# A transformer sandwich on eight cores: first weight pair in two transfers, a one-number ScalarE copy, and new step orders in the opening

## What was changed

The first pair of weights is loaded by two transfers of 128x512 numbers, the second with a semaphore of its own, which the split of the second half waits on. ScalarE gets a step `table.0`, a copy of one number; it stands in the order behind `norm.1`, ahead of `xhi.0.0`. The constants step `const.0` is now ScalarE's first step, ahead of the issue of the bias transfer (`brow.0`), and ScalarE's `bias.0`, which was second, comes behind `xhi.0.0`. The orders of all five engines differ in the opening (steps behind it are the same and in the same order):

```diff
 SP_ORDER
-x.0 x.1 w.0.0 w.1.0 w.2.0 w.3.0 w.4.0 w.5.0 w.6.0 w.7.0 w.8.0 w.10.0 w.11.0 w.9.0
+x.0 x.1 w.0.1 w.0.2 w.1.0 w.2.0 w.3.0 w.4.0 w.6.0 w.7.0 w.8.0 w.10.0 w.5.0 w.11.0 w.9.0
...
 ACT_ORDER
-brow.0 bias.0 const.0 centre.0.0 norm.0 centre.1.0 whi.0.1 xhi.0.0 norm.1 whi.1.1 xhi.1.0 whi.1.2 whi.2.2 whi.2.1
-qhi.0.0 khi.0 whi.3.0 kkeep.0 qkeep.0.0 qhi.0.1 qhi.1.0 whi.4.0 evac.0 khi.1 exp.0 qkeep.0.1 qhi.0.2 exp.1 phi.0
-qkeep.0.2 qhi.1.1 exp.2 phi.1 qkeep.0.3 exp.3 phi.2 kkeep.1 exp.4 phi.3 exp.5 qkeep.1.0 phi.4 phi.5 exp.6 exp.7
+const.0 brow.0 centre.0.0 norm.0 centre.1.0 whi.0.1 norm.1 table.0 xhi.0.0 bias.0 xhi.1.0 whi.1.1 whi.1.2 whi.2.2
+whi.2.1 qhi.0.0 khi.0 whi.3.0 kkeep.0 qkeep.0.0 qhi.0.1 whi.4.0 qhi.1.0 evac.0 khi.1 qkeep.0.1 exp.0 exp.1 qhi.0.2
+qkeep.0.2 kkeep.1 phi.0 exp.2 phi.1 exp.3 qhi.1.1 phi.2 qkeep.0.3 exp.4 phi.3 exp.5 qkeep.1.0 phi.4 phi.5 exp.6 exp.7
...
 DVE_ORDER
-fill.8 stats.0 stats.1 wlo.0.1 xlo.0.0 xlo.1.0 rope.0.0 klo.0 qlo.0.0 rope.0.1 rope.1.0 qlo.0.1 max.0 max.1 rope.0.2
-klo.1 rope.1.1 max.2 qlo.0.2 max.3 qlo.1.0 plo.0 qlo.1.1 plo.1 max.4 plo.2 max.5 ctx.0.0 plo.3 max.6 max.7 plo.4 plo.5
+fill.8 stats.0 stats.1 wlo.0.1 xlo.0.0 xlo.1.0 rope.0.0 klo.0 qlo.0.0 rope.0.1 rope.1.0 qlo.0.1 max.0 max.1 klo.1
+rope.0.2 qlo.1.0 rope.1.1 max.2 qlo.0.2 max.3 plo.0 plo.1 max.4 max.5 plo.2 ctx.0.0 plo.3 max.6 qlo.1.1 max.7 plo.4
...
 POOL_ORDER
-fill.3 fill.0 ident.0 fill.4 fill.2 tri.0 fill.5 fill.1 rsf.0.0 bias.0 rsf.1.0 whi.0.2 wlo.0.2 wlo.1.1 wlo.1.2 wlo.2.1
-wlo.2.2 wlo.3.2 fill.6 wlo.3.1 whi.5.0 vparts.0 whi.6.0 wlo.4.2 wlo.4.1 wlo.6.2 wlo.6.1 wlo.5.1 fill.7 whi.7.0 whi.8.0
-wlo.7.2 wlo.7.1 wlo.8.2 orders.0 wlo.5.2 wlo.10.1 wlo.8.1
+fill.3 fill.0 ident.0 fill.4 fill.2 tri.0 fill.5 rsf.0.0 fill.1 rsf.1.0 fill.6 whi.0.2 wlo.0.2 bias.0 wlo.1.1 wlo.1.2
+wlo.2.1 wlo.2.2 wlo.3.2 wlo.3.1 vparts.0 wlo.4.2 wlo.4.1 whi.6.0 wlo.6.2 wlo.6.1 fill.7 whi.7.0 whi.8.0 wlo.8.2
+wlo.7.2 wlo.7.1 whi.5.0 wlo.5.1 wlo.5.2 wlo.10.1 orders.0 wlo.8.1
...
 PE_ORDER
-warm.0 ... warm.17 lntr.0.0 warm.18 warm.19 heads.0.0 lntr.1.0 heads.0.1 heads.0.2 heads.1.0 heads.0.3 heads.1.3
-heads.0.4 heads.0.5 heads.1.1 heads.0.6 ktr.0 heads.1.2 qtr.0.0 heads.0.7 heads.0.8 scores.0 scores.1 heads.1.4
-shift.0 qtr.0.1 heads.1.5 shift.1 probt.0 scores.2 qtr.0.2 scores.3 shift.2 probt.1 qtr.0.3 shift.3 scores.4 probt.2
-pv.0 ktr.1 pv.1 scores.5 shift.4 probt.3 qtr.1.0
+warm.0 ... warm.14 lntr.0.0 warm.15 ... warm.19 lntr.1.0 heads.0.0 heads.0.1 heads.1.0 heads.0.2 heads.1.1 heads.0.3
+heads.1.2 heads.0.4 heads.0.5 ktr.0 heads.1.3 qtr.0.0 heads.0.6 heads.0.7 heads.0.8 scores.0 scores.1 qtr.0.1 heads.1.4
+shift.0 shift.1 heads.1.5 qtr.0.2 ktr.1 scores.2 probt.0 scores.3 shift.2 probt.1 qtr.0.3 shift.3 scores.4 probt.2
+scores.5 pv.0 pv.1 shift.4 probt.3 qtr.1.0
...
+        spare = sb(top, "spare_column", [P, 1], F32)
...
+        s_half = sem("s_second_half_of_first_pair")
...
         def before_hi(eng, i, h):
-            eng.wait_ge(*loaded(i))
+            eng.wait_ge(*((s_half, 16) if (i, h) == (0, 2) else loaded(i)))
...
             def load(i, n):
+                if i == 0:
+                    c = columns(0, n)
+                    sp.dma_start(raw[:, 0, c], w_in[0, :, c]).then_inc(s_half if n == 2 else loaded(0)[0], 16)
+                    return
...
+            def table():
+
+                act.wait_ge(*FILL[(8, 0)])
+                act.activation(spare[0:1, :], zeros[0:1, 0:1].bitcast(F32), ACT.Copy)
```

More of the change, by code:

```diff
@@ L75 @@
 SP_ORDER = """
-x.0 x.1 w.0.0 w.1.0 w.2.0 w.3.0 w.4.0 w.5.0 w.6.0 w.7.0 w.8.0 w.10.0 w.11.0 w.9.0 w.12.0 w.15.0 w.14.0 lp.0 w.13.0
-w.16.0 w.17.0 w.18.0 late.0 w.19.0 w.20.0 w.22.0 w.21.0 w.24.0 w.26.0 w.25.0 w.23.0 w.27.0 w.28.0 w.30.0 w.31.0 w.29.0
-w.32.0 w.34.0 w.33.0 out.0.0 out.1.0
+x.0 x.1 w.0.1 w.0.2 w.1.0 w.2.0 w.3.0 w.4.0 w.6.0 w.7.0 w.8.0 w.10.0 w.5.0 w.11.0 w.9.0 w.12.0 w.15.0 w.14.0 lp.0
+w.13.0 w.16.0 w.17.0 w.18.0 late.0 w.19.0 w.20.0 w.22.0 w.21.0 w.24.0 w.26.0 w.25.0 w.23.0 w.27.0 w.28.0 w.30.0 w.31.0
+w.29.0 w.32.0 w.34.0 w.33.0 out.0.0 out.1.0
 """
 ACT_ORDER = """
-brow.0 bias.0 const.0 centre.0.0 norm.0 centre.1.0 whi.0.1 xhi.0.0 norm.1 whi.1.1 xhi.1.0 whi.1.2 whi.2.2 whi.2.1
-qhi.0.0 khi.0 whi.3.0 kkeep.0 qkeep.0.0 qhi.0.1 qhi.1.0 whi.4.0 evac.0 khi.1 exp.0 qkeep.0.1 qhi.0.2 exp.1 phi.0
-qkeep.0.2 qhi.1.1 exp.2 phi.1 qkeep.0.3 exp.3 phi.2 kkeep.1 exp.4 phi.3 exp.5 qkeep.1.0 phi.4 phi.5 exp.6 exp.7
+const.0 brow.0 centre.0.0 norm.0 centre.1.0 whi.0.1 norm.1 table.0 xhi.0.0 bias.0 xhi.1.0 whi.1.1 whi.1.2 whi.2.2
+whi.2.1 qhi.0.0 khi.0 whi.3.0 kkeep.0 qkeep.0.0 qhi.0.1 whi.4.0 qhi.1.0 evac.0 khi.1 qkeep.0.1 exp.0 exp.1 qhi.0.2
+qkeep.0.2 kkeep.1 phi.0 exp.2 phi.1 exp.3 qhi.1.1 phi.2 qkeep.0.3 exp.4 phi.3 exp.5 qkeep.1.0 phi.4 phi.5 exp.6 exp.7
 qkeep.1.1 phi.6 exp.8 phi.7 whi.10.0 exp.9 phi.8 exp.10 phi.9 evac.1 chi.0 qkeep.1.2 phi.10 exp.11 whi.11.0 orders.0
@@ L95 @@
 DVE_ORDER = """
-fill.8 stats.0 stats.1 wlo.0.1 xlo.0.0 xlo.1.0 rope.0.0 klo.0 qlo.0.0 rope.0.1 rope.1.0 qlo.0.1 max.0 max.1 rope.0.2
-klo.1 rope.1.1 max.2 qlo.0.2 max.3 qlo.1.0 plo.0 qlo.1.1 plo.1 max.4 plo.2 max.5 ctx.0.0 plo.3 max.6 max.7 plo.4 plo.5
-ctx.0.1 max.8 ctx.0.2 max.9 plo.6 plo.7 max.10 ctx.0.3 plo.8 max.11 max.12 plo.9 clo.0 rope.1.2 plo.10 qlo.1.2
+fill.8 stats.0 stats.1 wlo.0.1 xlo.0.0 xlo.1.0 rope.0.0 klo.0 qlo.0.0 rope.0.1 rope.1.0 qlo.0.1 max.0 max.1 klo.1
+rope.0.2 qlo.1.0 rope.1.1 max.2 qlo.0.2 max.3 plo.0 plo.1 max.4 max.5 plo.2 ctx.0.0 plo.3 max.6 qlo.1.1 max.7 plo.4
+plo.5 ctx.0.1 max.8 ctx.0.2 max.9 plo.6 plo.7 max.10 ctx.0.3 plo.8 max.11 max.12 plo.9 clo.0 rope.1.2 plo.10 qlo.1.2
 bstat.0.0 max.13 max.14 back.0.0 plo.11 plo.12 max.15 xlo.0.1 plo.13 max.16 fvar.0.1 max.17 plo.14 route.0.0 max.18
@@ L108 @@
 POOL_ORDER = """
-fill.3 fill.0 ident.0 fill.4 fill.2 tri.0 fill.5 fill.1 rsf.0.0 bias.0 rsf.1.0 whi.0.2 wlo.0.2 wlo.1.1 wlo.1.2 wlo.2.1
-wlo.2.2 wlo.3.2 fill.6 wlo.3.1 whi.5.0 vparts.0 whi.6.0 wlo.4.2 wlo.4.1 wlo.6.2 wlo.6.1 wlo.5.1 fill.7 whi.7.0 whi.8.0
-wlo.7.2 wlo.7.1 wlo.8.2 orders.0 wlo.5.2 wlo.10.1 wlo.8.1 vparts.1 wlo.11.1 rsb.0.0 wlo.11.2 whi.9.0 wlo.9.1 wlo.10.2
-rsf.0.1 wlo.9.2 wlo.12.1 wlo.12.2 wlo.15.1 wlo.14.2 wlo.13.1 rsb.0.1 wlo.14.1 wlo.15.2 wlo.16.1 wlo.16.2 wlo.17.1
-wlo.17.2 rsf.0.2 wlo.18.2 wlo.18.1 rsb.1.0 wlo.20.1 wlo.19.1 wlo.20.2 rsf.1.1 wlo.19.2 wlo.21.2 wlo.22.2 wlo.22.1
@@ L114 @@
-wlo.21.1 rsb.1.1 wlo.24.1 wlo.24.2 rsf.1.2 wlo.23.1 wlo.23.2 wlo.25.2 wlo.27.2 wlo.26.2 wlo.27.1 wlo.26.1 wlo.25.1
-wlo.28.1 wlo.28.2 wlo.30.1 wlo.31.1 wlo.30.2 wlo.29.2 wlo.29.1 wlo.32.2 wlo.32.1 rsb.0.2 wlo.34.1 wlo.31.2 wlo.34.2
-rsb.1.2 rsf.0.3 wlo.33.1 rsf.1.3 wlo.33.2 rsb.0.3 rsb.1.3
+fill.3 fill.0 ident.0 fill.4 fill.2 tri.0 fill.5 rsf.0.0 fill.1 rsf.1.0 fill.6 whi.0.2 wlo.0.2 bias.0 wlo.1.1 wlo.1.2
+wlo.2.1 wlo.2.2 wlo.3.2 wlo.3.1 vparts.0 wlo.4.2 wlo.4.1 whi.6.0 wlo.6.2 wlo.6.1 fill.7 whi.7.0 whi.8.0 wlo.8.2
@@ new lines @@
+wlo.7.2 wlo.7.1 whi.5.0 wlo.5.1 wlo.5.2 wlo.10.1 orders.0 wlo.8.1 vparts.1 wlo.11.1 rsb.0.0 wlo.11.2 whi.9.0 wlo.9.1
+wlo.10.2 rsf.0.1 wlo.9.2 wlo.12.1 wlo.12.2 wlo.15.1 wlo.14.2 wlo.13.1 rsb.0.1 wlo.14.1 wlo.15.2 wlo.16.1 wlo.16.2
+wlo.17.1 wlo.17.2 rsf.0.2 wlo.18.2 wlo.18.1 rsb.1.0 wlo.20.1 wlo.19.1 wlo.20.2 rsf.1.1 wlo.19.2 wlo.21.2 wlo.22.2
+wlo.22.1 wlo.21.1 rsb.1.1 wlo.24.1 wlo.24.2 rsf.1.2 wlo.23.1 wlo.23.2 wlo.25.2 wlo.27.2 wlo.26.2 wlo.27.1 wlo.26.1
+wlo.25.1 wlo.28.1 wlo.28.2 wlo.30.1 wlo.31.1 wlo.30.2 wlo.29.2 wlo.29.1 wlo.32.2 wlo.32.1 rsb.0.2 wlo.34.1 wlo.31.2
@@ L117 @@
+wlo.34.2 rsb.1.2 rsf.0.3 wlo.33.1 rsf.1.3 wlo.33.2 rsb.0.3 rsb.1.3
 """
 PE_ORDER = """
-warm.0 warm.1 warm.2 warm.3 warm.4 warm.5 warm.6 warm.7 warm.8 warm.9 warm.10 warm.11 warm.12 warm.13 warm.14 warm.15
-warm.16 warm.17 lntr.0.0 warm.18 warm.19 heads.0.0 lntr.1.0 heads.0.1 heads.0.2 heads.1.0 heads.0.3 heads.1.3
-heads.0.4 heads.0.5 heads.1.1 heads.0.6 ktr.0 heads.1.2 qtr.0.0 heads.0.7 heads.0.8 scores.0 scores.1 heads.1.4
-shift.0 qtr.0.1 heads.1.5 shift.1 probt.0 scores.2 qtr.0.2 scores.3 shift.2 probt.1 qtr.0.3 shift.3 scores.4 probt.2
@@ L124 @@
[L124 to L138, removed]
+warm.0 warm.1 warm.2 warm.3 warm.4 warm.5 warm.6 warm.7 warm.8 warm.9 warm.10 warm.11 warm.12 warm.13 warm.14 lntr.0.0
@@ new lines @@
+warm.15 warm.16 warm.17 warm.18 warm.19 lntr.1.0 heads.0.0 heads.0.1 heads.1.0 heads.0.2 heads.1.1 heads.0.3 heads.1.2
+heads.0.4 heads.0.5 ktr.0 heads.1.3 qtr.0.0 heads.0.6 heads.0.7 heads.0.8 scores.0 scores.1 qtr.0.1 heads.1.4 shift.0
+shift.1 heads.1.5 qtr.0.2 ktr.1 scores.2 probt.0 scores.3 shift.2 probt.1 qtr.0.3 shift.3 scores.4 probt.2 scores.5
+pv.0 pv.1 shift.4 probt.3 qtr.1.0 shift.5 scores.6 probt.4 scores.7 probt.5 pv.2 pv.3 shift.6 qtr.1.1 shift.7 pv.4
+scores.8 probt.6 pv.5 heads.1.6 probt.7 scores.9 heads.1.7 scores.10 heads.1.8 pv.6 probt.8 pv.7 qtr.1.2 probt.9
@@ new lines @@
+scores.11 ctxtr.0 scores.12 probt.10 dense.0.0 dense.0.1 dense.0.2 dense.0.3 scores.13 qtr.1.3 probt.11 scores.14 pv.8
```

(17 more changed lines are left out.)

## The computation

```python
# 1 attention: 32 query heads over 8 key/value heads of 16 numbers, rotary positions, causal
qkv = x @ w_qkv.T + b_qkv;  probs = softmax(mask(rope(q) @ rope(k).T / 16));  out = (probs @ v) @ w_dense.T + b_dense
# 2 base matrix plus low-rank experts (28 experts, rank 8, top 2)
out = x @ base_W.T + sum_e gate_e * 2 * (x @ A_e.T) @ B_e.T
# 3 a Taylor-like sum of six orders plus a gated FFN of width 1248
out = approx(x) + (silu(x @ g.T) * (x @ u.T)) @ d.T
# 4 a gated FFN of width 512 with biases
out = (silu(x1) * x2) @ w3.T + b3,  x1, x2 = split(x @ w12.T + b12)
```

## Where the time went without the edit

| | before |
|---|---|
| median of 3 runs | 161.2 us (161.01 to 161.28) |
| the profiled execution: its time | 161.25 us |
| its span on the slowest core | 159.5 us (159.0 to 159.5 over the cores) |
| TensorE busy | 150.1 us, 94% |
| GpSimd busy | 109.5 us, 69% |
| VectorE busy | 103.8 us, 65% |
| ScalarE busy | 99.2 us, 62% |
| granted TensorE clock, all 40 slices | 9 tenths or more |
| chain of waits by engine | PE 73%, ACT 8%, DVE 7%, DMA 5%, issue 3% |

### Profiler output for the unedited kernel

The page is one execution under the profiler, slowest core; times in us unless marked ns, Lnnn a source line. Parts: engine busy times, 40 slices in busy tenths (PEclk is TensorE's granted clock), DMA queues, the critical chain, the costliest instruction groups (busy, mean ns, idle before and its releaser), DMA issues.

```text
span 159.5 us, 3100 instructions; the slowest of 8 cores (159.0 to 159.5 us)
## 1 busy us (share of the span) xinstructions
PE 150.1 (94%) x1032; PEld 127.5 (80%) x1032; DVE 103.8 (65%) x250; ACT 99.2 (62%) x178; POOL 109.5 (69%) x117
## 2 busy tenths in 40 slices
PE   6969999999989998999999999999999999999980
PEld 4649989888879787888888878888888877878970
DVE  1556799999999999978737551911105137975594
ACT  0897799899999999839747422905058452035311
POOL 7979999999588679587595872335957959235011
PEclk9999999999999999999999999999999999999999
DMA  4996742607514742792623190330098260000012
GB/s 134 205 323 193 215 136 31 222 18 230 166 12 138 196 130 67 235 271 99 179 93 124 33 350 15 103 160 4 0 256 254 64 219 1 0 0 0 0 38 98
DMA packets 6222, 19.99 MB, mean 125 GB/s; under 512 B 696, under 2 KB 1336, under 8 KB 6208
## 3 DMA queue, kind: packets, MB, share of 16 engines
q1 hardware_dynamic: 5904, 19.52, 40.8%
q10 hardware_dynamic: 304, 0.28, 0.5%
HBM read 19.27 MB, written 0.52 MB: 124 GB/s over the span
## 4 chain that ended last, share of the span: by engine, by line
PE 73%; ACT 8%; DVE 7%; DMA 5%; issue 3%; POOL 1%; POOLq 0%; DVEq 0%; ACTq 0%; SPq 0%
PE bank L960 27%; PE bank L1098 16%; PE bank L946 10%; PE bank L333 10%; DMA weights_raw<-w 3%; PE bank L1060 3%; DMA x_and_constants<-first 2%; PE bank L1020 2%; PE bank L1017 2%; ACT probs L578 2%; PE bank L339 1%; DVE minus_max L735 1%; PE bank L1162 1%; PE bank L1029 1%; DVE weights_hi_lo L672 1%
## 5 line engine op out<-in xcount | busy, mean ns | idle before, releaser
L446 POOL TENSOR_TENSOR weights_hi_lo<-weights_raw,weights_hi_lo 128x512 fp32r<-128x512 f32 x68 | 86.0, 1288 | 25.8 <-ACT weights_hi_lo L484 25.4
L960 PE MATMUL bank<-weights_hi_lo,xT_hi_lo 128*128 128x512 f32 x192 | 49.8, 400 | 0.0
L960 PEld LDWEIGHTS bank<-weights_hi_lo,xT_hi_lo 128*128 128x128 f32 x192 | 34.7, 188 | 7.7 <-issue 0.4
L484 ACT ACTIVATE weights_hi_lo<-weights_raw 128x1024 fp32r<-128x1024 f32 (+1 forms) x32 | 30.7, 979 | 11.6 <-PE bank L1098 6.3
L1098 PE MATMUL bank<-weights_hi_lo,hT_hi_lo 128*128 128x512 f32 (+1 forms) x114 | 30.2, 400 | 0.0
L946 PE MATMUL bank<-weights_hi_lo,xT_hi_lo 128*128 128x256 f32 x168 | 25.9, 289 | 0.7 <-ACT xT_hi_lo L522 0.4
L946 PEld LDWEIGHTS bank<-weights_hi_lo,xT_hi_lo 128*128 128x128 f32 x168 | 22.8, 188 | 2.3 <-ACT xT_hi_lo L522 0.9
L1098 PEld LDWEIGHTS bank<-weights_hi_lo,hT_hi_lo 128*128 128x128 f32 (+1 forms) x114 | 20.5, 188 | 4.2 <-ACT hT_hi_lo L610 0.2
L853 DVE TENSOR_TENSOR hT_hi_lo<-bank,hT_hi_lo 128x512 fp32r<-128x512 f32 (+3 forms) x14 | 8.2, 593 | 19.0 <-ACT hT_hi_lo L610 18.5
L735 DVE TENSOR_REDUCE minus_max<-bank 128x2 fp32r<-128x512 f32 (+1 forms) x24 | 16.2, 685 | 0.5 <-PE bank L1020 0.4
L740 DVE TENSOR_TENSOR probs_lo<-bank,probs_hi 128x512 f16<-128x512 f32 x24 | 16.2, 684 | 0.2
(11 more groups left out here) (143 smaller groups left out, 225.7 us busy)
## 6 DMA issues: line engine op xcount, KB each, us to landing
weights_raw<-w SPq DMA_DIRECT2D x34, 512.0 KB, 4.6
late_rows<-rows SPq DMA_DIRECT2D x1, 512.0 KB, 7.8
x_and_constants<-first SPq DMA_DIRECT2D x1, 308.0 KB, 3.4
x<-x SPq DMA_DIRECT2D x1, 256.0 KB, 3.9
weights_raw<-w SPq DMA_DIRECT2D x1, 256.0 KB, 4.7
out<-x_normed SPq DMA_DIRECT2D x2, 128.0 KB, 1.9
out<-x_normed ACTq DMA_DIRECT2D x2, 128.0 KB, 1.8
local_point<-rows SPq DMA_DIRECT2D x1, 64.0 KB, 4.3
```

Of the source, the lines that this page charges most:

```text
L446: pool.tensor_tensor(lo, full, hi, ALU.subtract).then_inc(w_lo["pool"], 1)
L484: act.activation(hi, full, ACT.Copy).then_inc(w_hi["act"], 1)
L960: ins = pe.matmul(bank, xT[t][:, a, k * P:(k + 1) * P], weight(name, k, b), start=s == 0 and k == 0 and b == 0, stop=final and s == 3 and ...
```

## Timing with the edit

The kernel now needs 2.2% more time.

The changed kernel took 164.7 us (median of 9 executions), beside 161.18 us for the kernel before (median of 10). The ratio is 1.0216 with a 95% interval of 1.0188 to 1.0243, so it is slower by about 3.5 us (0.0216 x 161.18). Predicted were 160.7 us, within 159.9 to 161.5.

A forecast was written before the change was run, and what follows sets the result against it. ScalarE and VectorE set the pace until TensorE is busy from about 11.8 us. About 0.5 us gained at 16 us, some 0.3 given back before 24 us, 0.3 won from moved transposes: 0.5 in all, 160.7 us, range 159.9 to 161.5.

The forecast's parts named there:

- The bias copy of 0.72 us: ScalarE's opening: leaving the path to the centring, partly replaced by issuing the bias transfer, brings tile 0's norm 0.3 to 0.6 us earlier.
- The table load: ScalarE's opening: tied to its first function, which still waits for x and the constants, it stays near 4.29 us.
- The low part of the first weights: VectorE's 1.44 us step, and behind it the first low product at 11.79 us, come 0.3 to 0.5 us earlier.
- GpSimd's late bias step: 1.29 us, moved to about 11.2 to 12.5 us before the first bias matmul; pushes low parts behind it about 1 us back.
- The one-number copy: Seventh among ScalarE's computing steps; does not move the table load and only costs 0.1 to 0.2 us.
- The key transposes of tile 1: Near 22 us, ahead of the third scores, they wait for a 0.28 us VectorE step; 0.52 us leaves the later stretch.
- The way to a slower time: Late bias and early key transposes stall TensorE about 1 us near 12.5 and 22 us, giving 161.7 us; slower 0.17.

## Looking back

### Why the prediction was wrong

The main cause of the slowdown is the late issue of a small transfer. ScalarE's constants step went ahead of the issue of the 16 KB bias transfer, and that step waits for x and the constants. So the transfer is issued at 4.47 us and not at 0.82 us, behind 2 MB of weights that the sync engine had requested. ScalarE can use it only at 11.0 to 13.5 us, differently on each core, and stands idle before its bias step for 1.3 to 4.0 us, with the split of tile 1's activations behind it; TensorE waits 1.1 to 3.7 us for that split, and on seven of the eight cores its granted clock is then below 1.00 between 12 and 20 us. With the issue alone put back to the front, the changed kernel took 160.69 us, 0.9969 of the kernel before (0.9951 to 0.9987), where the full change took 1.0216 of it.

Step by step:

- The bias copy of 0.72 us was to leave the path to the centring, and part of it to go to issuing the bias transfer there. This is the step that failed. The issue was priced as ScalarE's time (0.58 us in the trace, and it even overlaps the constants step), and when its data would arrive was not asked, so the sum has no term for a wait of ScalarE, which measured 1.3 to 4.0 us. The 1.29 us bias step on GpSimd was put at 11.2 to 12.5 us on the strength of that; on the slowest core it ran at 14.31 to 15.57.
- The table load was not to move and to stay near 4.29 us. Wrong, and in the change's favour: it started at 0.80 us. In the kernel before, the first activation (the bias step) had three waits ahead of it and the load stood behind the wait for the data; the new first activation (the constants step) has one wait, and the load is ahead of it. With only that swap made in the kernel before, the load started at 1.45 us and the time was 160.45 us, 0.9957 of before (0.9916 to 0.9998). The Trainium skill says (ScalarE: Activation LUTs, section Step-by-step: what each stage is for) that the compiler places the load right before the activation that needs it; the traces agree, and show that this can be ahead of the activation's wait (0.80 us) or behind it (4.29 us).
- The low part of the first weights was to come 0.3 to 0.5 us earlier. It came 1.33 us earlier on the slowest cores (8.37 against 9.70 us), mostly for the reason just given: on core 7 it started at 9.70 us before, at 8.57 us with that swap alone and at 8.08 us with the whole change.
- GpSimd's late bias step was to stand just ahead of the first bias matmul and to give back part of the gain. It did. With the transfer issued early, the first product began at 10.08 us on the slowest core (10.20 on the slowest core before) and TensorE did sixteen matmuls in a row, but the bias matmul ran at 12.80 us, after a wait of 0.3 us for GpSimd; before, it had run at 12.85 us. Over the eight cores the first product began 0.65 us earlier on average and the bias matmul 0.27 us, so over half of the earlier start was given back there.
- The one-number copy was to cost 0.1 to 0.2 us. It takes 0.18 us; the next step starts 0.09 us behind its start. It brings nothing forward, since it is not the first activation.
- The key transposes of tile 1, moved ahead, were to wait near 22 us for a step of VectorE, and to win 0.3 us later. Once the bias transfer is early, the list of waits has no wait of TensorE for VectorE there on any core; what their move wins was not measured by itself.
- The way to a slower time was priced at 161.7 us, for a late GpSimd step and early key transposes that stall TensorE for about 1 us. The late piece was the transfer itself, and the stall up to 3.7 us.

How the loss is made up can be read on core 0. Its span was 164.5 us in the changed kernel and 158.9 with the transfer issued early, 5.6 us less. TensorE's wait there was 3.7 us. And for the same 1032 matmuls TensorE was busy 152.7 us and not 150.6, 2.1 us more. The two make 5.8 us, about the difference. The longer busy time goes with the clock: after TensorE had idled it was granted 0.50 of full speed, the 1.2 GHz level, and from 16 to 20 us it did 20 matmuls, where in the kernel before it did 34 or 35 at 1.00. Twelve matmuls on zeros put into the wait kept the clock at 1.00 from 12 to 20 us on every core and brought the kernel from 1.0216 to 1.0128 of the time before, though the fillers themselves took 2.9 us. In the profiled executions the bias also came somewhat earlier with them (its step began at 10.1 to 12.6 us), so not all of that gain need be the clock's; but on core 7, where ScalarE waited 2.90 us for the bias in both kernels, the span was 160.5 us with the fillers and 162.2 without.

Why so small a transfer takes so long is shown in part. Issued at 0.82 us in the kernel before, ahead of most loads, it moved its first packet 1.0 to 1.3 us later. Issued at 3.8 to 4.5 us in the changed kernel, it moved its first packet only 4.2 to 5.8 us later; on core 0 the sync engine's queue moved 1.22 MB in that time. When the third and later weight pairs were held back until the bias had landed, ScalarE's bias step began at 9.5 to 10.7 us and not at 11.0 to 13.5, with the issue as late as before. So the traffic ahead makes up part of the delay: with 1 MB less of it the step began 1.5 to 2.8 us earlier, by the ends of these ranges. (That kernel took 1.0179 of the time before, as the held pairs came late in turn.) The Trainium skill says (DMA: Bandwidth & Descriptors, section Queues, rings and completion order) that the write which raises a transfer's semaphore lands only after every earlier write of the same DMA engine, across its queues. No run here separates that effect. It bears on the end of a transfer, and on core 0 some 5 of the 9 us from the issue to the bias step had passed before the first packet moved. The same section says that an engine takes turns between queues packet by packet, by which a small transfer on ScalarE's own queue could have gone by; its first packet, 4.2 to 5.8 us after the issue, shows no benefit of that. Whether it stood in its queue for that time or had not yet been put there, no run shows.

Two things stay open. The split of the first pair seems to be part of the loss: with one transfer for it, and the bias late, the kernel took 1.0079 of the time before (1.0034 to 1.0123). Its bias step began at 10.6 to 11.9 us, but each kernel has one execution with a trace, and that of the changed kernel was longer than the seven behind its ratio, so a later landing behind two half transfers is not shown. And the bias moves alone, made in the kernel before, cost 1.0124 (1.0057 to 1.0192), which is less than the full change, though the intervals touch. What TensorE had to do meanwhile may be the difference, since it waited at most 1.7 us there and its clock stayed at 1.00 from 12 to 20 us, but the bias step also began earlier (10.3 to 11.6 us), and the two were not separated.

### What to carry to other kernels

When a step that issues a DMA moves behind a wait, price the landing and not the issue: add up the bytes that other engines will have requested by then, and see what waits for it in program order behind the consumer. Issue small transfers that gate the opening first. And where cores that run the same program end at different times, look early for a transfer that lands at a different time on each; here the spans spread over 4.9 us with such a transfer late, and over 0.9 us with it early.

### What the runs showed of the hardware

- A 16 KB transfer issued at 0.8 us moved its first packet 1.0 to 1.3 us later; issued at 3.8 to 4.5 us, with 2.6 MB requested before it on another queue, 4.2 to 5.8 us later, and it let its consumer run at 11.0 to 13.5 us.
- A gap on TensorE of 1.4 us (core 1 of the changed kernel) was followed by a granted clock of 0.57 between 12 and 16 us, a gap of 1.1 us (core 5) by 1.00. Core 1 took 161.2 us and core 5 159.6. The length of the gap does not settle it: with only the bias moves made in the kernel before, a gap of 1.7 us was followed by 1.00.
- Which step is ScalarE's first activation decided whether the 1.28 us table load ran during the wait for the data (0.80 or 1.45 us) or behind it (4.29 us).
